# Waiting for the landing of an earlier scatter ahead of each new one

### What does this kernel compute?

```python
x = L0_attn_x                                   # (4, 256, 256)
x = _layernorm(x + attn(x, w_in, w_out))        # q, k, v, a, g; recurrence over chunks of 64
# the experts, E = 64, I = 176, K = 6, H = 256
probs = softmax(x @ gate_w.T)
topk_w, topk_idx = top_k(probs, K)
topk_w = topk_w / sum(topk_w)
combine = sum(one_hot(topk_idx, E) * topk_w[..., None], axis=1)
h = silu(einsum('th,eih->tei', x, experts_w1))
y = einsum('tei,ehi->teh', h, experts_w2)
routed_out = einsum('teh,te->th', y, combine)
g, u = split(x @ shared_gate_up.T, 2)
shared_out = silu(g) * u @ shared_down.T
x = _layernorm(x + routed_out + shared_out)
```

### Which lines change?

Ahead of a slot scatter GpSimd waits until the scatter three back has landed: until its semaphore has all that was sent to it so far. No wait is made where one of the last two scatters counts on the same semaphore. Ahead of the result scatter of expert e, from the fifth on, it waits until that of expert e - 4 has landed. Nothing else differs; the order of the scatters is the same.

```diff
+            AHEAD, PUTS = 3, 4
+            sent = []
+
             def spread(t, k):
                 n = t * K + k
+                if len(sent) >= AHEAD and sent[-AHEAD] not in sent[1 - AHEAD:]:
+                    pool.wait_ge(scattered[sent[-AHEAD]], 16 * sent.count(sent[-AHEAD]))
+                sent.append(k)
                 nc.gpsimd.indirect_dma_start(rows_dram, bass.IndirectOffsetOnAxis(ap=slot[:, n:n + 1], axis=0),
                                              x1[:, t, :], None, bounds_check=last_slot, oob_is_err=False
                                              ).then_inc(scattered[k], 16)
...
             def put_rows(e):
                 pool.wait_ge(found_ready, e // G + 1)
                 pool.wait_ge(y_copied, e + 1)
+                if e >= PUTS:
+                    pool.wait_ge(put[(e - PUTS) % U], 16 * ((e - PUTS) // U + 1))
                 nc.gpsimd.indirect_dma_start(part_dram, bass.IndirectOffsetOnAxis(ap=rid[:, e:e + 1], axis=0),
                                              ysb[:, e % U, :], None, bounds_check=last_row, oob_is_err=False
                                              ).then_inc(put[e % U], 16)
```

### What does the profiler show before the change?

How to read it: one execution, slowest core, us unless ns; L and a number is a source line. 1 busy time by engine, 2 the same in 40 slices (tenths; PEclk the granted TensorE clock), 3 DMA queues, 4 the chain that set the end, 5 groups by cost and what they waited for, 6 DMA issues and landing times.

```text
span 244.4 us, 4115 instructions
## 1 busy us (share of the span) xinstructions
PE 200.7 (82%) x1365; PEld 163.0 (67%) x1365; DVE 122.4 (50%) x379; ACT 97.8 (40%) x198; POOL 126.6 (52%) x123
## 2 busy tenths in 40 slices
PE   1999998988898999859999999999999999910000
PEld 1887787876686878647888888888888877600000
DVE  1246699999996662542432222333333213054994
ACT  2234668748576701002244443333334445410234
POOL 4032215477877777771435655666556567783000
PEclk9999999999999999967999999999999999985555
DMA  7999999999933335794899999999999762658914
GB/s 214 396 428 428 427 429 371 393 406 406 391 128 145 142 141 162 215 345 155 278 388 389 395 388 383 394 380 390 391 394 397 260 216 93 200 170 319 328 42 138
DMA packets 30216, 73.63 MB, mean 301 GB/s; under 512 B 4600, under 2 KB 15466, under 8 KB 28528
## 3 DMA queue, kind: packets, MB, share of 16 engines
q1 hardware_dynamic: 24240, 57.72, 63.7%
q0 software_dynamic: 5376, 14.56, 15.7%
q10 hardware_dynamic: 576, 1.05, 1.2%
HBM read 46.70 MB, written 28.70 MB: 309 GB/s over the span
## 4 chain that ended last, share of the span: by engine, by line
PE 54%; POOL 16%; DMA 10%; DVE 8%; issue 6%; ACT 2%; SPq 1%; ACTq 0%; DVEq 0%; POOLq 0%
POOL slot_rows L386 15%; PE bank L876 12%; PE bank L862 12%; PE bank L628 8%; PE bank L882 7%; PE bank L869 7%; PE bank L847 6%; DMA hsh<-part_rows 4%; DMA xg<-slot_rows 2%; DVE base L1212 2%; DMA xT<-x_t 2%; DMA slot_rows<-x,slot 2%; DVE bst L1220 1%; DVE base L1218 1%; DMA part_rows<-shared_mem,rid 1%
## 5 line engine op out<-in xcount | busy, mean ns | idle before, releaser
L424 POOL DMA_INDIRECT part_rows<-shared_mem,rid x64 | 65.4, 1022 | 47.0 <-ACT shared_mem L580 32.7
L386 POOL DMA_INDIRECT slot_rows<-x,slot x48 | 49.5, 1031 | 18.7 <-issue 14.3
L1180 DVE COPY shared_mem<-bank 128x512 f32<-128x512 f32 x32 | 22.0, 688 | 69.3 <-PE bank L847 69.2
L572 ACT ACTIVATE shared_mem<-bank 128x384 f32<-128x384 f32 x32 | 15.0, 492 | 77.5 <-PE bank L869 77.5
L628 PE MATMUL bank<-xT,win 128*128 128x256 f32 x160 | 39.1, 401 | 5.1 <-DMA xT<-x_t 5.1
L628 PEld LDWEIGHTS bank<-xT,win 128*128 128x128 f32 x160 | 31.5, 201 | 11.0 <-DMA xT<-x_t 5.1
L580 ACT ACTIVATE shared_mem<-bank,wts 128x256 f32<-128x256 f32 x64 | 25.4, 474 | 3.7 <-PE bank L882 1.5
L862 PE MATMUL bank<-shared_mem,w1s 128*128 128x128 f32 x192 | 24.9, 282 | 1.2 <-DVE shared_mem L1180 1.2
L862 PEld LDWEIGHTS bank<-shared_mem,w1s 128*128 128x128 f32 x192 | 23.5, 198 | 1.7 <-issue 1.7
L727 PE MATMUL bank<-x1T,guw 128*128 128x256 f32 (+1 forms) x96 | 23.0, 384 | 1.5 <-ACT shared_mem L468 0.8
L876 PE MATMUL bank<-w2s,shared_mem 128*128 128x256 f32 x96 | 24.2, 391 | 0.0
(11 more groups left out here) (145 smaller groups left out, 264.7 us busy)
## 6 DMA issues: line engine op xcount, KB each, us to landing
slot_rows<-xg SPq DMA_DIRECT2D x1, 10752.0 KB, 33.5
xg<-slot_rows SPq DMA_DIRECT2D x32, 336.0 KB, 6.5
w2s<-w SPq DMA_DIRECT2D x24, 384.0 KB, 9.5
w1s<-w SPq DMA_DIRECT2D x24, 352.0 KB, 7.2
hsh<-w SPq DMA_DIRECT2D x4, 384.0 KB, 7.2
hsh<-w SPq DMA_DIRECT2D x4, 352.0 KB, 5.7
win<-w_in SPq DMA_DIRECT2D x5, 256.0 KB, 7.2
xT<-x_t ACTq DMA_DIRECT2D x4, 256.0 KB, 5.9
```

The lines of the kernel that those rows point to most:

```text
L386: nc.gpsimd.indirect_dma_start(rows_dram, bass.IndirectOffsetOnAxis(ap=slot[:, n:n + 1], axis=0), x1[:, t, :], None, bounds_check=last_slo ...
L424: nc.gpsimd.indirect_dma_start(part_dram, bass.IndirectOffsetOnAxis(ap=rid[:, e:e + 1], axis=0), ysb[:, e % U, :], None, bounds_check=last ...
L1180: v.tensor_copy(xgT[:, j % UP, :], bank[j % 2][:, 0:2 * D]).then_inc(xt_copied, 1)
```

### How fast was the old version?

| what | value |
|---|---|
| time, median of 3 runs | 245.85 us (243.72 to 246.16) |
| profiled execution, its time and its span | 246.16 us, 244.4 us |
| TensorE matmuls busy | 200.7 us (82%) |
| GpSimd busy | 126.6 us (52%) |
| scatters of slot rows (L386), 48 | 49.5 us busy, first and last start 46.0 and 108.9 us |
| issue to landing of a slot scatter, least, median, most | 2.5, 4.0, 7.1 us |
| scatters of result rows (L424), 64 | 65.4 us busy, first and last start 115.0 and 220.2 us |
| issue to landing of a result scatter, least, median, most | 2.3, 5.4, 7.0 us |
| mean DMA rate | 301 GB/s |

### What was predicted before the run?

The prediction took GpSimd's back-to-back slot scatters to bound the kernel where the change first acts. It summed 245.85 + 5 to about 250.8 us and forecast 250.5 us, range 245 to 255.

### Faster or slower?

New time over old: 1.0146, so slower.

The changed kernel takes 251.31 us (median of 12 runs, 246.61 to 254.95); the kernel before, run beside it, takes 245.27 us (median of 12, 242.39 to 248.35). The comparison, which leaves out executions more than 1.5% above the fastest of their kernel (8 of the changed kernel's 12), gives a ratio of 1.0146 with a 95% interval of 1.0077 to 1.0214; the medians of all executions give 251.31 / 245.27 = 1.025. The change makes the kernel slower, by 3.6 us on the first measure and 6.0 us on the second.

A forecast was written before the change was run, and what follows sets the result against it.

The forecast's parts named there:

- The cause: Slot scatters, 44 to 64 us under weight loads: waits for the scatter three back bind, costing 5 to 6 us.
- A landing with three in flight: Slot scatters under the weight loads: landing shrinks from 5.9 to an estimated 5 us, so about 1.8 us a scatter.
- The strongest way to no slowdown: The 5.9 us is mostly scatters queueing; landing shrinks to about 3.6, time stays 245.5 us; chance of within 1%: 0.27.
- The weights done sooner: Weight-load stage: held-back scatters free the DMA engines, ending it a microsecond or two sooner and trimming the loss.
- Which matmul was held: TensorE at 107.84 us: the first expert's matmul waits on the gathered rows, so there is no slack.
- Nothing won back: GpSimd after the weight-load stage: it has no pause, so none of the 5 to 6 us is won back.
- The clock: TensorE idles longer before its first expert, which may cost a little clock: 0 to 1 us.
- The result scatters: Expert stage: four back is about 6.6 us, more than a typical landing of 5.4; nothing put down.
- The last slot scatters: End of the slot scatters: all add to one semaphore, so they get no wait.
- The sum: Whole kernel: 245.85 + 5 = about 250.8 us, with 250.5 us predicted; chance of slower by over 1%: 0.65.

### Why was the prediction right?

**The cause.** The prediction said that the waits for the scatter three back bind while the weights are loaded, and make the later experts' rows late. That is the main cause of the measured loss. With the waits of only the first twelve slot scatters the kernel took 251.75 us, against 244.78 for the kernel before that ran beside it; the whole change took 251.31 against 245.27. With the waits from the thirteenth on alone it took 245.53 us, against the same 244.78.

**A landing with three in flight.** This is the term that was mis-sized. The prediction reckoned that a landing would shrink from 5.9 to 5 us when fewer scatters are under way, so 1.8 us a scatter. It took 5.8 us in the median, and a scatter 2.2 us; the three landings that held GpSimd up one after the other took 6.43, 6.97 and 5.65 us. The tenth scatter started 7.3 us later after the first than before and the twelfth 8.2 us, where 5 to 6 us were expected for all of the stage. Fewer scatters in flight did not make each one quicker; the weight loads took the room (6.81 MB instead of 6.33 from 44 to 64 us). The Trainium skill says in "DMA: Bandwidth & Descriptors", section "Queues, rings and completion order", that each DMA engine takes turns between the queues that have work, a packet at a time. The trace agrees as far as it goes: a scatter's time to landing hung on the other queue's load (5.8 us under it, 2.5 without) and hardly on the number of scatters.

**The strongest way to no slowdown**, that the 5.9 us was mostly scatters queueing behind each other and would fall to 3.6, did not happen, by the same 5.8 us.

**The weights done sooner.** The prediction took off a microsecond or two because the scatters held back would let the weight loads end sooner. More bytes did go through, but the stage did not get shorter: the queue of the weight loads fell quiet at about 68 us before and 67 us after, which is some 22 us after the first slot scatter in both, as everything up to that scatter came 1.5 us earlier in the second trace.

**Which matmul was held.** The prediction called the turning of rows at 107.84 us the first expert's, and concluded that there was no slack. It was the turning of the fourth pair's rows; those of the first pair were turned at 99.82 us, without a wait. For the fourth pair the conclusion held: TensorE waited for its rows in both kernels (0.15 and 0.59 us), and their turning came 5.0 us later after the first slot scatter (111.38 - 44.49 against 107.84 - 45.99).

**Nothing won back.** This step failed, in the change's favour. The 39th slot scatter is the one that the load of the third pair's gathered rows waits for, and the fourth pair's load follows right behind. At the 39th, 6.5 us were left of the 8.2 of the twelfth: in the kernel before, three scatters in between took 1.39, 1.82 and 1.42 us in place of 0.97. When the fourth pair's load was issued 6.2 us were left. That load then took 4.05 us instead of 5.18. While it ran the scatters moved 0.18 MB in 4.0 us instead of 0.52 MB in 5.2 us, and the DMA engines were busy 0.85 instead of 0.95 of the time. With useless matmuls put into TensorE's pauses the same load took 6.20 us before and 4.31 after; there 6.3 us of later issue became 4.45 us of later work.

The waits of the last slot scatters may have a part in this. The load took 5.18, 5.87, 6.20 and 6.00 us in the traces of four kernels without those waits (the last of them has the waits of the first twelve scatters), and 4.05, 4.44 and 4.31 us in three that had them, where they hold back scatters just ahead of the load or during it. This is one trace of each kernel, and no run tried it by itself.

**The clock.** The prediction allowed 0 to 1 us. TensorE stood still for 5.2 us ahead of its first expert pair, where the kernel before stood 2.6 us ahead of its third, and in both the granted clock had fallen to 1.2 GHz by the end of the pause: four matmuls that turn rows took 1.1 us instead of 0.65. In the shortest execution of the changed kernel the clock was back at 2.4 GHz by 110.1 us (the same four matmuls took 0.66 us there), and TensorE worked on without a long pause. From the turning of the fourth pair's rows to that of the fifth and sixth pair's took 3.55 us (111.38 to 114.93), where the kernel before needed 5.73 us at the lower clock (107.84 to 113.57). So in that execution the change gave 2.2 us of clock back, and only 70.4 - 67.6 = 2.9 us of delay were left. In an execution of 253.29 us of the kernel with the first twelve waits alone TensorE paused a second time, 2.67 us ahead of the third pair, and the clock was still down from 108 to 116 us:

```profile
108.00:116.00 8.00, 5.14 (x26) 3.78 (x25) 3.40 (x19) 0.49 (x1) 5.84 (x6) 0.50 0.94 301
```

There the turning of the fifth and sixth pair's rows began 74.5 us after the first scatter. That is 3.6 us more than in an execution of 247.98 us with the waits of all slot scatters and none of the result scatters, where the second pause was 1.20 us. Of these, 1.6 us are the clock (5.16 us against 3.56 from the turning before it) and 1.6 us a longer load of rows (6.00 against 4.44 us).

Over its 12 runs the changed kernel had a mean clock of 0.933 or 0.934 in the three shortest and 0.911 or 0.912 in the three longest. With TensorE's pauses filled with useless matmuls its median was 249.32 us, 2.0 us lower, and none of its 5 runs was above 250.75. But the kernel before that ran beside it was also quicker that time, 243.69 against 245.27 us, so that the loss shrank only from 6.0 to 5.6 us. The same treatment of the kernel before gave 244.84 against 244.99 us: its slow clock in the trace cost nothing that the medians show. So the clock's share of the loss is 0.4 us by one comparison and 2 us by the other, of some 6 us, and is not settled. The Trainium skill, page "TensorE: Matmul & The Clock Gate", section "What's actually happening", has the same two levels, with the lower one as the default that activity lifts; the windows here, 0.50 with pauses and 1.00 with filler, agree.

**The result scatters.** Put down as free, and they were. With their waits alone the kernel took 243.71 us against 244.78, though GpSimd stood in them for 13.3 us: it has pauses of that size in the expert stage, and a landing is usually over four scatters later.

**The last slot scatters.** The prediction gave them no wait, as it took them all to count on one semaphore. The last nine count on two, and two scatters did wait, where the one three back counts on another semaphore (idle 1.22 us at 107.1 and 1.76 us at 113.6 us, 0.30 of each being issue). With only the waits from the thirteenth scatter on, the time was 0.2 to 1.2% above the kernel before, while TensorE's work on the fifth and sixth pair began no later than before (67.7 us after the first scatter against 67.6). Which of these waits makes that, those at 63 and 69 us or the late ones, was not tried.

**The sum.** 250.5 us was forecast and 251.31 measured. That the two are so close is partly luck, because terms were off both ways: 8.2 us at the twelfth scatter where 5 to 6 had been put down; no shorter stage, where a microsecond or two had been taken off; 1.7 us on the way to the 39th scatter and 1.1 us (1.9 with the pauses filled) on the load of rows, both put at nothing; and the clock, which gave 2.2 us back in the shortest execution and costs an unsettled 0.4 or 2 us by the medians.

### What carries over to other kernels?

A wait for an earlier DMA is free if its landing time, at the load of that very stage, is shorter than the issue time of what lies between, or if the engine would have stood still anyway: here 3 x 1.28 = 3.8 us covers a landing of 2.5 us and not one of 5.9, and the result scatters' 13.3 us of waits cost nothing. Do not count on a landing getting shorter because fewer of one's own transfers are in flight; ask first who else holds the DMA engines. And a delay that opens a longer pause on TensorE should be priced as a spread, since the clock after the pause differs between executions: from 108 to 116 us it was 0.87 of full speed in the shortest one and 0.50 in the one of 253.29 us.

### What was not expected of the hardware?

- Scatters of 128 rows of 1,344 bytes landed in 5.8 us with at most three in flight (5.8 / 2.2 = 2.6 on average) and in 5.9 us with four to five (5.9 / 1.28), under weight loads, and in 2.5 us without them. For the last of these the Trainium skill ("DMA: Bandwidth & Descriptors", section "Anatomy of one DMA — SWDGE (gpsimd) path") has 2.0 us plus bytes over 436 GB/s; for 172,032 bytes that is an estimate of 2.4 us, and the trace agrees. The other 3.3 us of the 5.8 come with the weight loads.
- A longer pause of TensorE need not cost more clock than a shorter one. After the pause of 5.2 us, the stretch from the turning of the fourth pair's rows to that of the fifth and sixth took 3.55 us in one execution. In another, with the waits of the first twelve scatters alone and a second pause of 2.67 us, it took 5.16 us; in the kernel before, with a pause of 2.6 us, 5.73 us.
- One 128 x 256 float32 matmul of the program is two instructions and takes 0.44 us at the full clock (22 of them, 44 instructions, 9.74 us), which is twice what had been reckoned for it.
